# The second pass's h times w2 as a transposed Strassen product, with w1's split halves read back from DRAM

## What was changed

In the second pass alone, h times w2 is computed in transposed form: w2 is the stationary operand, h the moving one with 448 tokens, and the result is held as outputs by tokens in `acc_t`. It is a Strassen product too: seven products, each in two parts of 128 output rows, each part three matmuls of 448 columns, 42 in a step. Three of the seven (`P1`, `P2`, `P6`) stand among the first product's seven, the other four behind them. The sums of w2's blocks (`S1` to `S4`) are formed and split on POOL, which also forms the low halves of three blocks of h; the differences of h's blocks (`T1` to `T4`) and their low halves are formed on VectorE, their high halves on ScalarE. VectorE adds the 14 parts from PSUM onto `acc_t`. Behind the last step, `acc_t` is transposed in seven tiles on TensorE (`turn_y`), and VectorE combines each tile with the gate and the residual. In the first pass the finished halves of w1's sums are stored to a DRAM scratch, and the second pass reads them back instead of forming them again.

```diff
+MH = D // 2
+W2_BLOCK = {"A12": (0, 0), "A11": (1, 0), "A21": (1, 1), "A22": (0, 1)}
+W2_DIRECT = ["A12", "A11", "A22"]
+W2_SUMS = ["S1", "S2", "S3", "S4"]
+SECOND = {"P1": ("A11", "B11"), "P2": ("A12", "B21"), "P3": ("S4", "B22"), "P4": ("A22", "T4"), "P5": ("S1", "T1"),
+          "P6": ("S2", "T2"), "P7": ("S3", "T3")}
+H_BLOCK = {"B21": 0, "B12": 1, "B11": 2, "B22": 3}
+H_HOME = {"B21": 0, "B22": 1, "B11": 2, "T1": 3, "T2": 4, "T3": 5, "T4": 6}
+H_SUMS = ["T1", "T3", "T2", "T4"]
+H_LOWS = ["T1", "T3", "T2", "T4"]
+POOL_H_LOWS = ["B21", "B11", "B22"]
+SECOND_ORDER = ["P1", "P2", "P6", "P5", "P7", "P3", "P4"]
+SECOND_LAST = ["P2", "P1", "P5", "P6", "P7", "P4", "P3"]
+SECOND_ONTO = ("P6", "P7", "P4", "P3")
+SECOND_BANK = {"P1": 0, "P6": 0, "P7": 0, "P4": 0, "P2": 2, "P5": 2, "P3": 2}
+SECOND_GOAL = {"P1": (0, 0), "P2": (0, 0), "P6": (0, 1), "P5": (1, 1), "P7": (1, 1), "P3": (0, 1), "P4": (1, 0)}
+NZ = 2 * len(SECOND)
+Z_AFTER = {3: (0, 1), 4: (2, 3), 5: (4, 5)}
+Z_AMONG = 6
...
+        def h_operand(b, name, s):
+
+            f = H_HOME[name]
+            if f < 4:
+                return hs[b][:, s, f // 2, (f % 2) * TH:(f % 2 + 1) * TH]
+            return hx[b][:, s, f - 4, :]
+
+        def w2_sum_parts(b, s):
+
+            return w2s[b][:, s, :, :].rearrange("p h (f n) -> p (h f) n", f=2)
+
+        def w2_operand(b, name, s):
+
+            if name in W2_SUMS:
+                return w2_sum_parts(b, s)[:, W2_SUMS.index(name), :]
+            return w2x[b][W2_DIRECT.index(name)][:, s, :]
 
...
+            def store_w1(g):
+
+                p, e, j = g
+                sp.wait_ge(w1_split, upto(2, g, 2))
+                alone(sp, passed["sp"])
+                sp.dma_start(w1_scratch[e, j], w1s[j % 2][:, :, :, :, :].rearrange("p s m c n -> p (s m c n)").bitcast(F32)
+                             ).then_inc(w1_stored[j % 2], 16)
+
+            def reload_w1(g):
+
+                p, e, j = g
+                sp.wait_ge(mix_psum, upto(NM, g, -NM))
+                if at(g, (1, 0, 0)) or at(g, (1, 0, 1)):
+                    sp.wait_ge(w1_stored[j], 8 * NE * JS)
+                alone(sp, passed["sp"])
+                sp.dma_start(w1s[j % 2][:, :, :, :, :].rearrange("p s m c n -> p (s m c n)").bitcast(F32), w1_scratch[e, j]
+                             ).then_inc(w1_ready[j % 2], 16)
+
...
+            def second_t(g, order, k):
+
+                p, e, j = g
+                name, m = order[k // 2], k % 2
+                w, h = SECOND[name]
+                if k == 0:
+                    pe.wait_ge(w2_split, upto(1, g, 1))
+                    pe.wait_ge(w2_read, since_turn(1, g, 1))
+                    if at(g, (1, 0, 0)):
+                        pe.wait_ge(y_added, upto(NM, g, 0))
+                if m == 0:
+                    if h in POOL_H_LOWS:
+                        pe.wait_ge(h_pool_lo, since_turn(3, g, POOL_H_LOWS.index(h) + 1))
+                    else:
+                        pe.wait_ge(h_sum_lo, since_turn(4, g, H_LOWS.index(h) + 1))
+                same = [i for i, of in enumerate(order) if SECOND_BANK[of] == SECOND_BANK[name]]
+                at_ = same.index(k // 2)
+                if at_:
+                    pe.wait_ge(z_added, since_turn(NZ, g, 2 * same[at_ - 1] + m + 1))
+                elif not at(g, (1, 0, 0)):
+                    pe.wait_ge(z_added, since_turn(NZ, g, 0))
+                bank = ps[SECOND_BANK[name] + m]
+                cols = slice(m * P, (m + 1) * P)
+                for n, (s, i) in enumerate(((0, 0), (0, 1), (1, 0))):
+                    mm = pe.matmul(bank[:, 0:TH], w2_operand(j % 2, w, s)[:, cols], h_operand(j % 2, h, i),
+                                   start=name not in SECOND_ONTO and n == 0, stop=n == 2,
+                                   skip_group_check=name in SECOND_ONTO)
+                mm.then_inc(z_psum, 1)
+
+            def turn_b2():
+
+                for d in range(KC):
+                    tr = pe.transpose(mb[3][:, d * 16:(d + 1) * 16], b2_sum[0:16, d * P:(d + 1) * P], ident[0:16, 0:16])
+                tr.then_inc(b2_turned, 1)
+
+            def turn_y(t):
+
+                pe.wait_ge(z_added, NZ * NE * JS - (2 if (t + 1) * P <= TH else 0))
+                if t >= 4:
+                    pe.wait_ge(y_out, t - 3)
+                for d in range(KC):
+                    tr = pe.transpose(mb[t % 4][:, d * P:(d + 1) * P], acc_t[d][:, t * P:(t + 1) * P], ident[:, :])
+                tr.then_inc(y_turned, 1)
+
...
+                turned = before[0] == 1
                 if turns(g):
                     for t in range(PT):
                         second(before, t)
                 if at(g, (0, 0, 1)):
                     for qt in range(2):
                         last_y(qt)
+                if at(g, (1, 0, 0)):
+                    turn_b2()
                 for i in range(NM):
                     product(g, i)
                     if isinstance(e, int) and e == NE - 1 and j == 1 and i in (0, 2, 4):
                         gate(p, i // 2)
-                    if i == TILE_AMONG and not turns(g):
+                    if turned:
+                        for k in Z_AFTER.get(i, ()):
+                            second_t(before, SECOND_ORDER, k)
+                    elif i == TILE_AMONG and not turns(g):
                         second(before, 0)
-                if not turns(g):
+                if turned:
+                    for k in range(Z_AMONG, NZ):
+                        second_t(before, SECOND_ORDER, k)
+                elif not turns(g):
                     for t in range(1, PT):
                         second(before, t)
 
             steps(pe, step, (0, 0, 1))
-            for t in range(NM):
-                second((NP - 1, NE - 1, JS - 1), t)
+            for k in range(NZ):
+                second_t((NP - 1, NE - 1, JS - 1), SECOND_LAST, k)
+            for t in range(PT):
+                turn_y(t)
...
+            def h_difference(g, name):
+
+                p, e, j = g
+                a_, b_, out = {"T1": (h_full[:, 1, :], h_full[:, 2, :], h_diff[:, 0, :]),
+                               "T3": (h_full[:, 3, :], h_full[:, 1, :], h_full[:, 1, :]),
+                               "T2": (h_full[:, 3, :], h_diff[:, 0, :], h_diff[:, 1, :]),
+                               "T4": (h_full[:, 0, :], h_diff[:, 1, :], h_diff[:, 0, :])}[name]
+                if name == "T1":
+                    dve.wait_ge(h_act, upto(4, g, 3))
+                    if not at(g, (1, 0, 0)):
+                        dve.wait_ge(h_sum_lo, since_turn(4, g, 0))
+                elif name == "T3":
+                    dve.wait_ge(h_act, upto(4, g, 4))
+                    dve.wait_ge(h_summed, since_turn(4, g, 1))
+                elif name == "T2":
+                    dve.wait_ge(h_summed, since_turn(4, g, 1))
+                else:
+                    dve.wait_ge(h_summed, since_turn(4, g, 3))
+                    dve.wait_ge(h_sum_lo, since_turn(4, g, 1))
+                dve.tensor_tensor(out, a_, b_, ALU.subtract).then_inc(h_summed, 1)
+
+            def h_sum_low(g, name):
+
+                b = g[2] % 2
+                src = {"T1": h_diff[:, 0, :], "T3": h_full[:, 1, :], "T2": h_diff[:, 1, :], "T4": h_diff[:, 0, :]}[name]
+                dve.wait_ge(h_sum_hi, since_turn(4, g, H_SUMS.index(name) + 1))
+                sub(h_operand(b, name, 1), src, h_operand(b, name, 0)).then_inc(h_sum_lo, 1)
+
+            def add_t(g, order, k):
+
+                p, e, j = g
+                name, m = order[k // 2], k % 2
+                a_, half = SECOND_GOAL[name]
+                d = 2 * a_ + m
+                home = acc_t[d][:, half * TH:(half + 1) * TH]
+                same = [i for i, of in enumerate(order) if SECOND_GOAL[of] == (a_, half)]
+                nth = same.index(k // 2)
+                dve.wait_ge(z_psum, since_turn(NZ, g, k + 1))
+                bank = ps[SECOND_BANK[name] + m][:, 0:TH]
+                if at(g, (1, 0, 0)) and nth == 0:
+                    dve.wait_ge(b2_ready, 1)
+                    dve.tensor_scalar(home, bank, b2_col[:, d:d + 1], None, ALU.add).then_inc(z_added, 1)
+                else:
+                    if nth:
+                        dve.wait_ge(z_added, since_turn(NZ, g, 2 * same[nth - 1] + m + 1))
+                    dve.tensor_tensor(home, bank, home, ALU.add).then_inc(z_added, 1)
+
+            def result_t(t):
+
+                dve.wait_ge(y_turned, t + 1)
+                if t == 0:
+                    dve.wait_ge(x2_last_loaded, 16)
+                dve.wait_ge(out_stored[t], 16)
+                dve.scalar_tensor_tensor(acc[:, t, :], mb[t % 4][:, :], token_gate[:, t:t + 1], x2_last[:, t, :],
+                                         ALU.mult, ALU.add).then_inc(y_out, 1)
 
...
+            def sums_t(g, before, i):
+                if i == 0 and before:
+                    h_sum_low(before, "T1")
+                    h_difference(before, "T4")
+                elif i == 1:
```

(170 more changed lines are left out.)

80 lines of the change are left out of this document (49 added, 31 removed).

## The computation

```python
x = x + tanh(g_xattn[0]) * xattn(layernorm(x), ctx, ...)      # 8 x 224 tokens, 512 wide
xf = layernorm(x).reshape(-1, 512)                            # 1792 tokens
norm_g = ...                                                  # one number per token, from the gate
h = gelu(einsum('nd,edh->neh', xf, w1) + b1)                  # 8 experts, 512 -> 1024
y = einsum('neh,ehd->ned', h, w2) + b2                        # 1024 -> 512
out = (y * norm_g[:, None, None]).sum(axis=1)                 # all experts are summed
x = x + tanh(g_ffn[0]) * out
```

## Where the time went without the edit

| | |
|---|---|
| time, median of 3 runs (lowest to highest) | 1821.08 us (1820.44 to 1821.96) |
| the profiled execution: its time, its span | 1821.18 us, 1819.4 us |
| PE busy | 1796.5 us, 99% |
| PEld busy | 1617.9 us, 89% |
| DVE busy | 1234.7 us, 68% |
| POOL busy | 1164.1 us, 64% |
| ACT busy | 869.9 us, 48% |
| DMA traffic | 110.35 MB, mean 61 GB/s |

### One profiled run, no edit

The page is one execution under the profiler, slowest core; times in us unless marked ns, Lnnn a source line. Parts: engine busy times, 40 slices in busy tenths (PEclk is TensorE's granted clock), DMA queues, the critical chain, the costliest instruction groups (busy, mean ns, idle before and its releaser), DMA issues.

```text
span 1819.4 us, 31887 instructions
## 1 busy us (share of the span) xinstructions
PE 1796.5 (99%) x9720; PEld 1617.9 (89%) x9720; DVE 1234.7 (68%) x2056; ACT 869.9 (48%) x1700; POOL 1164.1 (64%) x900
## 2 busy tenths in 40 slices
PE   8999999999999999999999999999999999999999
PEld 7999999999999878888888888888888888888887
DVE  6888888888888866565655555577665656565647
ACT  6767677677766843333333424344333333333333
POOL 5525445263544679676767676699877676777743
PEclk9999999999999999999999999999999999999999
DMA  5111102021120222212121111122311111212111
GB/s 171 44 37 40 57 20 63 20 63 40 34 69 16 92 97 70 70 46 69 47 68 51 64 57 59 47 72 97 128 59 59 57 63 52 68 47 69 46 47 52
DMA packets 52057, 110.35 MB, mean 61 GB/s; under 512 B 13208, under 2 KB 25496, under 8 KB 52000
## 3 DMA queue, kind: packets, MB, share of 16 engines
q1 hardware_dynamic: 52000, 109.64, 18.6%
HBM read 98.61 MB, written 11.01 MB: 60 GB/s over the span
## 4 chain that ended last, share of the span: by engine, by line
PE 96%; DVE 2%; ACT 1%; issue 1%; DMA 0%; SPq 0%; ACTq 0%; DVEq 0%
PE bank L800 33%; PE scores L772 29%; PE bank L634 20%; PE scores L705 5%; PE bank L715 4%; PE bank L727 4%; PE bank L641 1%; DVE xs L921 0%; PE scores L858 0%; DMA ctx_raw<-in_ctx 0%; ACT hs L1387 0%; DVE acc L1094 0%; ACT probs L1280 0%; DVE hs L921 0%; DVE h_sum L1067 0%
## 5 line engine op out<-in xcount | busy, mean ns | idle before, releaser
L800 PE MATMUL bank<-w2s,hs 128*128 128x512 f32 x2688 | 630.9, 390 | 2.3 <-DVE acc L1094 1.2
L800 PEld LDWEIGHTS bank<-w2s,hs 128*128 128x128 f32 x2688 | 504.3, 188 | 102.9 <-DVE acc L1094 1.6
L772 PE MATMUL scores<-xs,w1s 128*128 128x448 f32 x2646 | 558.5, 366 | 3.7 <-ACT h_sum L1236 1.6
L772 PEld LDWEIGHTS scores<-xs,w1s 128*128 128x128 f32 x2646 | 496.3, 188 | 51.3 <-issue 3.2
L921 DVE TENSOR_TENSOR hs<-h_full,hs 128x448 fp32r<-128x448 f32 x256 | 272.3, 1064 | 196.6 <-ACT hs L1387 195.5
L1236 ACT ACTIVATE h_sum<-scores 128x448 f32<-128x448 f32 x189 | 103.1, 545 | 607.6 <-PE scores L772 607.6
L1094 DVE TENSOR_TENSOR acc<-bank,acc 128x512 f32<-128x512 f32 x337 | 225.0, 686 | 48.2 <-PE bank L800 46.1
L1079 DVE TENSOR_TENSOR h_sum<-scores,h_sum 128x448 f32<-128x448 f32 x189 | 117.9, 624 | 169.1 <-PE scores L772 121.0
L1476 POOL TENSOR_SCALAR probs<-probs,row_inv 112x750 f32<-112x750 f32 x60 | 130.7, 2179 | 99.2 <-DVE row_inv L1010 99.2
L1386 ACT ACTIVATE h_full<-h_sum,b1T 128x448 f32<-128x448 f32 x193 | 128.8, 668 | 120.1 <-DVE h_sum L1079 81.1
L1578 POOL CAST w1s<-w_stage 128x768 fp32r<-128x768 f32 x64 | 53.7, 839 | 202.1 <-PE scores L772 202.1
(11 more groups left out here) (130 smaller groups left out, 2302.3 us busy)
## 6 DMA issues: line engine op xcount, KB each, us to landing
w_stage<-in_L_ffn_w SPq DMA_DIRECT2D x128, 512.0 KB, 3.5
ctx_raw<-in_ctx SPq DMA_DIRECT2D x16, 376.0 KB, 3.1
ctx_raw<-in_ctx SPq DMA_DIRECT2D x14, 374.0 KB, 3.0
xa<-in_x SPq DMA_DIRECT2D x16, 224.0 KB, 2.7
xres<-in_x SPq DMA_DIRECT2D x16, 224.0 KB, 2.7
x_scratch<-xres SPq DMA_DIRECT2D x16, 224.0 KB, 2.3
xt_scratch<-yT SPq DMA_DIRECT2D x16, 224.0 KB, 2.8
x_raw<-xt_scratch SPq DMA_DIRECT2D x4, 896.0 KB, 8.1
```

Of the source, the lines that this page charges most:

```text
L772: mm = pe.matmul(product_bank(g, name)[:, 0:TH], w1s[j % 2][:, s, W_OF[name], kc, :], xs[:, i, m, kc, :], start=opens and n == 0, stop=n == 5,
L800: mm = pe.matmul(bank[:, :], hs[j % 2][:, s, ht, t * P:(t + 1) * P], w2s[j % 2][:, m, ht, :], start=n == 0, stop=n == 5)
```

## On the chip

The edit hardly moved the run time (-0.34%).

Over five executions each, the changed kernel takes 1814.74 us (1812.77 to 1817.33) against 1821.08 us (1819.82 to 1822.25): the ratio is 0.9966, with a 95% interval of 0.9952 to 0.9981, 6.3 us faster. The profiled execution has a span of 1815.6 us (1819.4 us before) at a mean granted clock of 0.997.

The account below looks back on a forecast made before the run. The prediction took TensorE to bound the second pass, with VectorE near 17.2 us a step afterwards. From 1821 us it took 22 us gained and added 10 us given back: 1809 us, range 1790 to 1836, with 0.66 for faster.

Parts of the forecast that it names:

- the middle step: Second pass: a step of 17.98 us, bound by TensorE, becomes about 17.3 us; 32 x 0.7 = 22 us gained.
- narrower matmuls: Second pass: 42 matmuls go from 512 to 448 columns, 24 ns each, 1.0 us per step, 32 us over 32 steps.
- w1 read back from DRAM: Second pass: w1's splitting, POOL time off the path, moves out of this pass; no gain counted.
- VectorE's load: Second-pass step: 17 x 0.54 + 8 x 1.0 = 17.2 us of VectorE, where TensorE needs 17.0.
- The rival: Second pass: lock-outs average eight operations at 1.4 us, VectorE needs 20.4 us a step, about 1908 us; slower overall had 0.25.
- Given back: Second pass and end: 7 us at the end plus 3 us in steps storing results or computing the gate, 10 us.
- Behind the last product: Kernel's end: seven tiles turned by 28 transposes and combined only after the last product, 28 x 0.21 + 0.75 = 7 us.
- The first steps of the second pass and the gate: Steps that also store pass one's results or compute the gate: VectorE has no slack left, 3 us given back.

## Looking back

### Why the prediction was right

It forecast 1809 us, faster; measured were 1814.74 us, faster. The direction was right, and so was the source of the gain. The size of the middle step came out right for a reason that did not hold, and the sum gave back too little.

**The main cause of the gain: narrower matmuls in a stretch that TensorE bounds.** The prediction took 24 ns for the 64 columns fewer, 1.0 us for the 42 matmuls of a step. In the second pass the 24 steps from the sixth on take 17.18 us on average instead of 18.05 us. When the 42 matmuls were given 512 columns again, with all else of the change kept, these steps took 18.12 or 18.16 us, 0.96 us more. So the columns are the whole gain, and the transposed form by itself costs 0.1 us a step. The 28 steps from the fourth to the 31st save 21.0 us together, 489.23 against 510.20 us; with 512 columns they took 516.15 us.

**The middle step: the right size, partly by luck.** The prediction took a step of 17.98 us, subtracted 1.0 us, and put 0.3 us back because VectorE would need 17.2 us: 17.3 us. The step before is 18.05 us; 17.98 us ends with the 35th of the last 36 matmuls. Less 1.0 us that is 17.05 us, which is the shortest step measured. The 17.31 us that the 28 steps average are 17.18 us in most of them and 19.48 us in the fourth. VectorE's load added nothing, as shown below.

**w1 read back from DRAM: off the path, as predicted.** With only this part added to the kernel before, the same 28 steps took 510.36 us instead of 510.20 us, though VectorE's mean low half fell from 1041 to 623 ns because POOL held it up less.

**VectorE's load: too high in the prediction, and the wrong measure.** The prediction summed 9.2 us for 17 operations from PSUM and 8 us for eight operations with both sources in SBUF, 17.2 us for a step of 17.0. From 1310 to 1482 us, ten steps, VectorE is busy for 155.57 of 172 us, which is 15.6 us a step. The eight were mis-sized: the differences take 0.61 to 0.74 us and the low halves 0.63 to 1.1 us, 0.82 us on average instead of 1.0. The 0.74 us that the prediction called undisturbed was not: that low half began inside a POOL cast, and one that POOL leaves alone takes 0.63 us.

The rival, that POOL's lock-outs raise the mean to 1.4 us and bring 1908 us, did not come true. But the 1.6 us of idle time in a step are no room. With two more subtractions on VectorE ahead of the T2 difference the kernel took 1901 us, although VectorE still sat idle for 16% of the time. What counts is the order: VectorE forms T2, one of the four differences of h's blocks; ScalarE copies T2 before it copies the first product of x times w1 out of its PSUM bank; and the third product of x times w1 waits for that copy. In the changed kernel this chain already ends last. The lines are TensorE's first products of one step, ScalarE's copies of T2 and of the first product, the weight loads from the third product on, and then the waits of weight loads from 1310 to 1760 us (us in total, times, longest):

```profile
1407.95 5.12 PE L867 MATMUL scores<-xs,w1s 128*128 128x448 f32 x24
...
1409.32 0.58 ACT L1468 ACTIVATE hx<-h_diff 128x448 fp32r<-128x448 f32 x1 [1.20 <-DVE h_diff L1273]
1409.80 0.53 ACT L1468 ACTIVATE h_sum<-scores 128x448 f32<-128x448 f32 x1
...
1410.38 2.33 PEld L867 LDWEIGHTS scores<-xs,w1s 128*128 128x128 f32 x12 [0.21 <-ACT h_sum L1468]
...
PEld scores L867 <- ACT h_sum L1468: 3.4, 17, 0.3
```

The second copy ends at 1410.33, and the weight load that waited for it begins at 1410.38. Neither the kernel before nor the one with 512 columns has such a wait in that window. Loads run ahead of their matmuls, so the matmuls lose less than the loads: in the step from 1373.63 us two starts of matmuls there are 0.30 and 0.31 us behind the one before them, elsewhere 0.20 us. By an estimate, the 17.18 us less the 17.05 us of the shortest step, this and the slower pace told at the end cost 0.1 us a step together. So there was no margin left. Whether another order of ScalarE's copies would make room in the middle steps was not tried.

**Given back: 10 us in the prediction, 17 us in the trace.** The 17 us are the profiled execution's, the slowest of the five; the median one gave back less. They count the four steps outside the 28 against the kernel before as they are. The prediction gave those four their 0.7 us too, and on its own count they and the end gave back 20 us. Its terms:
- Behind the last product: 7 us predicted, 5.5 us measured, by two errors that nearly cancel. The prediction added 28 transposes of 0.21 us and one combination of 0.75 us. The transposes take 3.57 us, since they are 128 columns wide and the figure was that of a 448-column matmul. But they are not what takes the time: VectorE's seven combinations begin 0.7 us after them and take 4.69 us in a row, to 1812.20 us, where the kernel before had one behind its last matmuls.
- The last step: nothing predicted, 4.7 us measured. With no first product behind it to hide VectorE's additions, TensorE waits 3.28 and 1.21 us for them. With the last step's differences and low halves cut to 64 columns the stretch shrank by 3.6 us.
- The first steps of the second pass and the gate: 3 us predicted for both. The step behind the gate shows one wait, of 0.56 us; the first three steps cost 6.4 us. Of these, 3.0 us go when the seven combinations of the first pass's results are cut to 64 columns, and 1.2 us more in the fourth step. They are VectorE's own work (11.3 us in the changed kernel), and it had room for them before. Up to 2 us is clock, below. The rest is the start of the pass itself, where no h times w2 stands between two first products. There TensorE waits 2.41 us for ScalarE; with ScalarE's copies of the differences moved behind its copy of the first product this wait was gone, but VectorE's waits took its place, and only 0.1 us was left of the gain.

**The clock.** The prediction has no term for it. In the profiled execution of the changed kernel TensorE runs 10.2 us at half clock (1.2 GHz) ahead of its last matmul, in the kernel before not at all. 3.4 us of these follow the 2.41 us wait at the start of the second pass. Granted clock (the column behind the busy times) of the changed kernel there:

```profile
1240.00:1247.40 7.40, 4.76 (x23) 3.73 (x22) 4.36 (x6) 5.12 (x9) 7.22 (x6) 1.00 0.58 206
1247.40:1254.00 6.60, 6.60 (x25) 5.95 (x26) 5.12 (x7) 2.24 (x4) 6.42 (x10) 0.74 0.12 50
```

The other 6.8 us, from 626.8 us on, lie at the end of attention, before the changed product. Four of the six variants run show 3.4 or 6.8 us of it at that place, two none, and nothing here settles what brings it. By half of 6.8 us it could have cost 3.4 us, but the second pass began only 0.49 us later than before. The five executions took 1812.77 us at a mean granted clock of 0.999, 1813.21 at 0.998, 1814.74 and 1817.33 at 0.997, and 1816.65 at 0.995, so the clock is likely a part of their spread.

### What to carry to other kernels

A product cut by an eighth gives nearly all of its columns (0.87 of 1.0 us) in the steps that TensorE bounds, and nothing at the start of the pass and the end of the loop, where the additions and differences that it moved to other engines have nothing to hide behind: price those ends step by step. An engine's idle share is no margin. Follow the shortest chain to a PSUM bank, across every engine's order of work, and ask by how much its last member is early. Ask it of the weight loads too: the profile lists their waits where it lists none of the matmuls behind them.

### What the runs showed of the hardware

- **Half clock comes in some executions and not in others after the same wait.** Five executions have a wait of 2.41 to 2.46 us at the start of the second pass. With it came 3.4 us at half clock in the changed kernel and with the 512 columns, and none with the last step's differences cut to 64 columns, with the first pass's results cut to 64 columns, or with two more subtractions on VectorE. Waits of 0.7 and 1.1 us in the fourth step were followed by none in the changed kernel and by 3.4 us with the last step's differences cut. The 3.28 us wait of the last step was followed by none in the changed kernel, by 3.4 us at half clock when ScalarE's copies at the start of the pass were moved, and by 6.8 us when the first pass's results were cut to 64 columns. With two more subtractions on VectorE, waits of 1.9 us, one in each step, brought it 17 times in 28 steps, and the steps that it touched took 1.5 us longer than the others. By an estimate, half of 3.4 us, each costs 1.7 us where TensorE has work.
- **VectorE's two-source operation and a POOL operation shut each other out, a cast too.** Timeline of VectorE and POOL, first in the changed kernel (an addition and three casts, with the VectorE operations beside them), then in the kernel before:

```profile
1409.98 0.73 POOL L1887 TENSOR_TENSOR w_sums<-w_stage,w_sums 128x256 f32<-128x256 f32 x1 [0.18 <-POOL w_sums L1883]
1410.18 1.01 DVE L1071 TENSOR_TENSOR hs<-h_diff,hs 128x448 fp32r<-128x448 f32 x1
...
1411.30 0.63 DVE L1273 TENSOR_TENSOR h_diff<-h_full,h_diff 128x448 f32<-128x448 f32 x1
1411.39 0.80 POOL L1896 CAST w2x<-w_stage 128x256 fp32r<-128x256 f32 x1
...
1412.14 0.40 POOL L1896 CAST w2x<-w_stage 128x256 fp32r<-128x256 f32 x1
```

```profile
1413.45 0.63 DVE L921 TENSOR_TENSOR hs<-h_full,hs 128x448 fp32r<-128x448 f32 x1 [0.82 <-ACT hs L1387]
...
1414.50 0.83 POOL L1578 CAST w1s<-w_stage 128x768 fp32r<-128x768 f32 x1 [4.31 <-PE scores L772]
...
1415.07 0.74 DVE L921 TENSOR_TENSOR hs<-h_full,hs 128x448 fp32r<-128x448 f32 x1
```

  In the changed kernel the first VectorE operation ends 0.48 us after POOL's addition. Of the casts of one size, those that begin behind a VectorE two-source operation take 0.80 us, and the one that gets in first 0.40 us. In the kernel before, the low half that begins inside the cast takes 0.74 us instead of 0.63 us and ends 0.48 us after the cast; so do all 24 such pairs from 1310 to 1740 us, with 0.72 to 0.90 us.

  The Trainium skill, page "SBUF — State Buffer", section "SBUF: two separate sides", calls the port pair of the two engines an exclusive lock, held for the whole instruction. For additions and casts the traces agree (the end 0.48 us after POOL's, and the cast of 0.80 instead of 0.40 us).
- **A 448-column matmul has two paces at full clock.** In the changed kernel groups of six follow each other after 1.21 to 1.22 us (203 ns each) in some stretches and after 1.24 us (207 ns) in others; in the kernel before only the faster pace is seen from 1320 to 1730 us. The slower pace makes a step of 84 up to 0.3 us longer; nothing here shows what selects it.
